# A decoder block on one core: first stage reordered, its barrier removed, softmax sums folded into the exponent

**Trace summary.** One profiled execution on the slowest core, in us unless ns is written; L12 is line 12 of the kernel. 1 busy time (PEld: TensorE's weight loads), 2 busy tenths in 40 slices (PEclk: granted clock), 3 DMA queues, 4 the chain that ended last, 5 costly groups with the idle time before them and its releaser, 6 DMA issues. The chain is left out here.

```text
span 3227.4 us, 45086 instructions
## 1 busy us (share of the span) xinstructions
PE 2676.8 (83%) x13112; PEld 1038.7 (32%) x13160; DVE 2525.0 (78%) x4604; ACT 1469.1 (46%) x2426; POOL 156.2 (5%) x147
## 2 busy tenths in 40 slices
PE   6888989986777746666678799999999549999998
PEld 3443432221111113333334322222224324444443
DVE  5866859999989979999988588898887865444454
ACT  2330023434999989999822145555550011222211
POOL 0000023330000000000000000011110000000000
PEclk9999999995555559999988999999999779999999
DMA  8533112222333323333214533434447310000000
GB/s 283 180 134 111 65 66 91 91 116 98 125 120 121 124 98 99 107 97 105 65 65 134 175 80 97 115 101 107 112 132 270 112 40 27 27 27 26 26 27 27
DMA packets 196502, 324.47 MB, mean 101 GB/s; under 512 B 32281, under 2 KB 118297, under 8 KB 187025
## 3 DMA queue, kind: packets, MB, share of 16 engines
q1 hardware_dynamic: 192160, 306.12, 29.7%
q10 hardware_dynamic: 4208, 16.78, 1.3%
HBM read 192.32 MB, written 130.51 MB: 100 GB/s over the span
## 5 line engine op out<-in xcount | busy, mean ns | idle before, releaser
L1387 DVE TENSOR_REDUCE stats<-bank 128x1024 f32 (+1 forms) x352 | 408.0, 1218 | 65.1 <-PE bank L832 32.7
L1246 ACT ACTIVATE arena<-arena,scale 128x512 bf16<-128x512 int8 x512 | 408.1, 803 | 53.5 <-DVE arena L1625 53.5
L892 PE MATMUL bank<-arena 64*128 64x512 bf16 x512 | 306.4, 605 | 105.0 <-DVE arena L1618 67.0
L1264 ACT ACTIVATE arena<-arena,scale 128x512 f32<-128x512 int8 x512 | 367.0, 802 | 13.1 <-DMA arena<-dq_scr 13.1
L1618 DVE CUSTOM_DVE_ANT_0 arena<-bank,arena,fac 128x512 int8<-128x512 f32 x512 | 349.8, 748 | 23.2 <-PE bank L892 10.0
L1765 DVE TENSOR_REDUCE arena<-bank 128x2 f32<-128x1024 f32 x256 | 312.5, 1223 | 55.4 <-PE bank L984 39.9
L1331 ACT ACTIVATE arena<-bank 128x1024 f32<-128x1024 f32 x256 | 248.0, 1022 | 190.0 <-PE bank L1000 190.0
L1365 ACT ACTIVATE arena<-bank,arena,fac 128x512 f32<-128x512 f32 x128 | 99.5, 777 | 456.4 <-PE bank L1152 456.4
L1234 ACT ACTIVATE arena<-bank,floor_c,fac 128x1024 int8<-128x1024 f32 x96 | 115.6, 1204 | 352.6 <-PE bank L832 302.0
L1028 PE MATMUL bank<-arena 128*32 128x512 f32 x2048 | 270.1, 604 | 0.0
L832 PE MATMUL bank<-arena 128*128 128x512 bf16 x989 | 242.4, 385 | 23.5 <-DVE arena L1560 13.5
(11 more groups left out here) (197 smaller groups left out, 3484.8 us busy)
## 6 DMA issues: line engine op xcount, KB each, us to landing
dq_scr<-arena SPq DMA_DIRECT2D x128, 256.0 KB, 2.0
arena<-dq_scr SPq DMA_DIRECT2D x128, 256.0 KB, 2.7
arena<-half_scr SPq DMA_DIRECT2D x256, 128.0 KB, 2.9
qkv_scr<-arena SPq DMA_DIRECT2D x8, 3072.0 KB, 9.6
arena<-in_x SPq DMA_DIRECT2D x16, 1024.0 KB, 8.1
half_scr<-arena SPq DMA_DIRECT2D x32, 512.0 KB, 4.1
arena<-qkv_scr SPq DMA_DIRECT2D x128, 128.0 KB, 2.2
x_scr<-arena SPq DMA_DIRECT2D x16, 1024.0 KB, 4.3
```

The costliest lines, as they stand in the source:

```text
L892: return mm(dst, qE[r, h // 2, P * t:P * t + P], kE[r, h // 2, :], start=True, stop=True)
L1246: last = A(e_dump[:, NT * (h % 2) + t, :], dq8[:, h % 4, t, :], ACT.Exp, bias=negm_b[:, par, c:c + 1], scale=scale[:, S_DOTS:S_DOTS + 1], ...
L1264: A(eG[:, s % 2, t, :], dqG[:, s % 4, t, :], ACT.Exp, bias=negm_g[:, par, c:c + 1], scale=scale[:, S_DOTS:S_DOTS + 1]).then_inc(S("eG_done ...
L1387: return V.tensor_reduce(dst, src, ax, ALU.max, apply_absolute_value=True)
```

**Starting point.**

| what | value |
|---|---|
| time, median of 3 | 3226.74 us (3224.62 to 3227.4) |
| the profiled execution's own time | 3229.4 us |
| its span | 3227.4 us |
| TensorE, VectorE, ScalarE busy | 83%, 78%, 46% of the span |
| first stage with its barrier, until `qkv_size` starts | 0 to 263.20 us |
| stage of the attention weights, first to last exp (L1264) | 1193.6 to 1602.7 us |
| VectorE, `turned_out` (L1650), 128x2048 out of PSUM | 1218 ns, 128 times |
| VectorE, `pair_peak` (L1387 on the arena), 128x512 f32 | 676 ns |
| VectorE, the chain from row sums to barrier 6 | 1180.83 to 1187.52 us |

**Task.**

```python
h = (x - mu) * rsqrt(var + eps)                      # x (8, 512, 512)
h = h * fq_round(ln_gamma) + fq_round(ln_beta)
qkv = fq_floor(fq_floor(h) @ fq_round(w_qkv))        # 16 heads of 64
dots = fq_floor(einsum('bhnd,bhmd->bhnm', q, k) * temp)
attn = fq_floor(softmax(dots, axis=-1))
out = einsum('bhnm,bhmd->bhnd', attn, v)
...
k2 = key_value @ Wk + bk                             # key_value is ctx_768 (8, 512, 384)
v2 = key_value @ Wv + bv                             # for the cross attention, much later
```

**Change tried.** First stage: the context of batch 0 and Wv are loaded ahead of x, and Wk after Wv has landed. The turning of the context is split from the values (`turn_ctx`, `ctx_turned_out`) and comes ahead of the turning of z, on TensorE and on ScalarE. Barrier 2 is gone: TensorE waits for h and for the evacuation of its banks only; the first two h are loaded as soon as the last z is turned; the peak of h and the first quantisation come ahead of the last batch's bias and key split on VectorE. Attention weights: the logarithm of each row sum, with one Newton step, is subtracted in the exponent, so that one VectorE instruction of 128x2048 floors a whole head where four of 128x512 did; `pair_out` goes from ScalarE to VectorE.

```diff
@@ -47,7 +47,7 @@
 CLIP_FLOOR = float(np.exp(np.float32(-CLIP_SPAN)))
 FLOOR = -0.5 + 2.0 ** -17
 ENGINES = 5
-STAGES = (2, 3, 5, 6, 7, 8, 9, 10, 11, 12, 13)
+STAGES = (3, 5, 6, 7, 8, 9, 10, 11, 12, 13)
 NORM = 2 * NT + 3 + 9
 
 
...
@@ -296,7 +295,10 @@
         negm_b = cE(F32, 2, H * NT)
         sum_b = cE(F32, 2, H * NT)
         e_dump = cE(BF16, 2 * NT, T)
-        floor_row = Carve(max(cD.at, cE.at))(F32, T)
+        cF = Carve(max(cD.at, cE.at))
+        floor_row = cF(F32, T)
+        sum_back = cF(F32, NB * H * NT)
+        log_sum = cF(F32, NB * H * NT)
 
         cG = Carve()
         vG = cG(BF16, 2, NT, INNER)
@@ -305,7 +307,6 @@
         aG = cG(BF16, 2, NT, T)
         aTG = cG(BF16, 2, NT, T)
         negm_g = cG(F32, 2, H * NT)
-        rq_g = cG(F32, 2, H * NT)
         KEPT = NB * PAIRS - PAIRS // 2
         oG = cG(F32, KEPT, T)
         oG_last = vG[:, 0].rearrange("p t n -> p (t n)").bitcast(F32).rearrange("p (a t) -> p a t", t=T)
@@ -415,15 +416,25 @@
 
             def load_ctx(b):
                 sp.dma_start(cx[:, b % 2], tok(ctx_768[b])).then_inc(S(f"c_in{b % 2}"), 16)
+            load_ctx(0)
+            sp.dma_start(Wv_s, chunk(Wv)).then_inc(S("wI_in"), 16)
             load_x(0)
-            load_ctx(0)
-            for dst, src in ((Wv_s, Wv), (Wk_s, Wk)):
-                sp.dma_start(dst, chunk(src)).then_inc(S("wI_in"), 16)
             load_x(1)
+            sp.wait_ge(S("wI_in"), 16)
+            sp.dma_start(Wk_s, chunk(Wk)).then_inc(S("wI_in"), 16)
             with nc.allow_non_contiguous_dma(reason="a column of 512 numbers"):
                 sp.dma_start(bk16, col(bk)).then_inc(S("wI_in"), 16)
             sp.dma_start(bv_s, bv.rearrange("(a n) -> a n", a=1).broadcast_to([P, D])).then_inc(S("wI_in"), 16)
             load_ctx(1)
+
+            def load_h(b):
+                if b >= 2:
+                    sp.wait_ge(S("h8_done"), b - 1)
+                sp.dma_start(hC[:, b % 2], h_scr[b]).then_inc(S(f"h_in{b % 2}"), 16)
+
+            def store_hq(b):
+                sp.wait_ge(S("hq_ready"), b + 1)
+                sp.dma_start(hq_scr[b], hqC[:, b % 2]).then_inc(S(f"hq_stored{b % 2}"), 16)
             for b in range(NB):
                 if b + 2 < NB:
                     sp.wait_ge(S("z_turned"), b * NT + NT)
@@ -432,6 +443,11 @@
                     load_ctx(b + 2)
                 sp.wait_ge(S("h_ready"), b * KC + KC)
                 sp.dma_start(h_scr[b], hB[:, b % 2]).then_inc(S(f"h_stored{b % 2}"), 16)
+                if b == NB - 1:
+                    sp.wait_ge(S("z_turned"), NB * NT)
+                    for n in (0, 1):
+                        sp.wait_ge(S(f"h_stored{n}"), 16)
+                        load_h(n)
                 sp.wait_ge(S("v_ready"), b * NT + NT)
                 for o in range(KC):
                     sp.dma_start(v_scr[b * KC + o], vI[:, :, P * o:P * o + P]).then_inc(S("v_stored"), 16)
@@ -439,23 +455,15 @@
                 for n in (0, 1):
                     sp.dma_start(half_scr[2 + n][b * KC:b * KC + KC].rearrange("o p t -> p o t"), k_halves[:, n]
                                  ).then_inc(S("k_stored"), 16)
-            sp.wait_ge(S("h_stored0"), 16 * NB // 2)
-            sp.wait_ge(S("h_stored1"), 16 * NB // 2)
-            barrier(sp, 2)
-
+            for n in (0, 1):
+                sp.wait_ge(S(f"h_stored{n}"), 16 * NB // 2)
+            for b in range(NB):
+                store_hq(b)
+                if b + 2 < NB:
+                    load_h(b + 2)
 
...
-
-            def load_h(b, par):
-                sp.wait_ge(S("h8_done"), b + 1)
-                sp.dma_start(hC[:, par], at4(h_scr, b)).then_inc(S(f"h_in{par}"), 16)
-
-            def store_hq(b, par):
-                sp.wait_ge(S("hq_ready"), b + 1)
-                hold(sp)
-                sp.dma_start(at4(hq_scr, b), hqC[:, par]).then_inc(S(f"hq_stored{par}"), 16)
-            ahead(sp, load_h, store_hq)
             sp.wait_ge(S("hq_stored0"), 16 + 16 * NB // 2)
             sp.wait_ge(S("hq_stored1"), 16 + 16 * NB // 2)
             sp.wait_ge(S("v_stored"), 64 * NB)
...
@@ -731,7 +739,6 @@
             over_partitions(1, S_GAMMA, S_BETA + 1)
             over_partitions(2, S_WQKV, S_WOUT + 1)
             over_partitions(3, S_H, S_H + 1)
-            barrier(pool, 2)
             over_partitions(4, S_QKV, S_QKV + 1)
...
@@ -794,13 +801,15 @@
                     pe.wait_ge(S("kv_evac"), before + 1)
                 return bank[:, 4 + n % 4, :]
 
-            def ctx_values(b):
+            def turn_ctx(b):
                 pe.wait_ge(S(f"c_in{b % 2}"), 16 * (b // 2) + 16)
                 for k in range(CC):
                     dst = kv_bank(b, k)
                     for t in range(NT):
                         last = nc.tensor.transpose(dst[:, P * t:P * t + P], cx[:, b % 2, t, P * k:P * k + P], ident[:, :])
                     last.then_inc(S("kv_mm"), 1)
+
+            def ctx_values(b):
                 for t in range(NT):
                     dst = kv_bank(b, CC + t)
                     if t == 0:
@@ -815,15 +824,19 @@
                     for k in range(CC):
                         last = mm(dst, Wk_s[:, k, P * o:P * o + P], cxT[:, k, :], start=k == 0, stop=k == CC - 1)
                     last.then_inc(S("kv_mm"), 1)
-            pe.wait_ge(S("wI_in"), 16 * 4)
+            turn_ctx(0)
+            pe.wait_ge(S("wI_in"), 16)
             ctx_values(0)
             turn_z(0)
+            pe.wait_ge(S("wI_in"), 16 * 4)
             ctx_keys(0)
             for b in range(1, NB):
+                turn_ctx(b)
                 turn_z(b)
                 ctx_values(b)
                 ctx_keys(b)
-            barrier(pe, 2)
+            pe.wait_ge(S("h_ready"), NB * KC)
+            pe.wait_ge(S("kv_evac"), NB * UNITS_K)
 
             def qkv_unit(hq, dst, u):
 
...
@@ -1195,16 +1208,17 @@
                     A(hB[:, b % 2, k, :], bank[:, k, :], ACT.Identity, bias=bet[:, k:k + 1], scale=gam[:, k:k + 1]
                       ).then_inc(S("h_ready"), 1)
 
+            def ctx_turned_out(b):
+                for n in range(CC):
+                    act.wait_ge(S("kv_mm"), b * UNITS_K + n + 1)
+                    A(cxT[:, n, :], bank[:, 4 + n % 4, :], ACT.Copy).then_inc(S("kv_evac"), 1)
+
             def values_kept(b):
-                for n in range(CC + NT):
+                for n in range(CC, CC + NT):
                     act.wait_ge(S("kv_mm"), b * UNITS_K + n + 1)
-                    src = bank[:, 4 + n % 4, :]
-                    if n < CC:
-                        A(cxT[:, n, :], src, ACT.Copy).then_inc(S("kv_evac"), 1)
-                    else:
-                        if n == CC and b:
-                            act.wait_ge(S("v_stored"), 64 * b)
-                        A(vI[:, n - CC, :], src, ACT.Copy).then_inc(S("kv_evac"), 1)
+                    if n == CC and b:
+                        act.wait_ge(S("v_stored"), 64 * b)
+                    A(vI[:, n - CC, :], bank[:, 4 + n % 4, :], ACT.Copy).then_inc(S("kv_evac"), 1)
 
             def keys_kept(b):
                 for o in range(KC):
@@ -1214,16 +1228,16 @@
                         act.wait_ge(S("split_done"), (b - 1) * KC + o + 1)
                     A(t32[:, o, :], bank[:, 4 + n % 4, :], ACT.Identity, bias=bk16[:, o:o + 1], scale=HALF
                       ).then_inc(S("kv_evac"), 1)
+            ctx_turned_out(0)
             values_kept(0)
-            act.wait_ge(S("gam_ready"), 1)
             act.wait_ge(S("b16_ready"), 1)
             h_out(0)
             keys_kept(0)
             for b in range(1, NB):
+                ctx_turned_out(b)
                 h_out(b)
                 values_kept(b)
                 keys_kept(b)
-            barrier(act, 2)
             barrier(act, 3)
 
 
@@ -1247,11 +1261,11 @@
                                  scale=scale[:, S_DOTS:S_DOTS + 1], accum_out=sum_b[:, par, c:c + 1])
                     last.then_inc(S("sum_done"), 1)
             batches(act, sums)
+            act.wait_ge(S("rows_kept"), NB)
+            A(log_sum, row_sum[:, :], ACT.Ln).then_inc(S("log_done"), 1)
+            act.wait_ge(S("log_done"), 1)
+            A(sum_back, log_sum, ACT.Exp, scale=-1.0).then_inc(S("log_done"), 1)
             barrier(act, 6)
-
-            def pair_out(b, p):
-                act.wait_ge(S("pvG_mm"), b * H + 16 + 2 * p + 2)
-                A(pair_of_o(b * PAIRS + p), bank[:, 4 + p % 4, :], ACT.Copy).then_inc(S("oG_evac"), 1)
 
             def weigh(b, par):
                 for s in range(H):
@@ -1263,10 +1277,7 @@
                         c = NT * s + t
                         A(eG[:, s % 2, t, :], dqG[:, s % 4, t, :], ACT.Exp, bias=negm_g[:, par, c:c + 1],
                           scale=scale[:, S_DOTS:S_DOTS + 1]).then_inc(S("eG_done"), 1)
-                    if s % 2 and not (is_batch(b, 0) and s < 3):
-                        pair_out(b, (s - 3) // 2)
             through(act, weigh)
-            pair_out(NB, -1)
```

(44 more changed lines are left out.)

**Effect.** Faster: a run takes 2.5% less time than it did.

The changed kernel takes 3145.82 us (median of 4, 3144.11 to 3146.72) against 3225.69 us before: a ratio of 0.9751, 95% interval 0.9734 to 0.9768. The profiled execution's span is 3144.0 us, 83.4 us less.

| mark | before, us | after, us | lead, us |
|---|---|---|---|
| second batch's first turning on TensorE | 49.56 | 45.50 | 4.1 |
| last key matmul's row of the first stage, start | 239.19 | 202.19 | 37.0 |
| products for the size of qkv start | 263.20 | 214.04 | 49.2 |
| score matmuls of the softmax sums start | 762.7 | 711.0 | 51.7 |
| first exp of the attention weights | 1193.6 | 1143.2 | 50.4 |

What follows compares the result with a forecast made beforehand. The prediction took TensorE to bound the first stage, and ScalarE before and VectorE after the change to bound the attention weights. 3226.7 - 46 - 31 gave about 3150 us, range 3124 to 3180.

Steps and rivals of the forecast that it cites:

- The order in the batches: First stage: turning the context first saves 3.1 us idle and 1.7 us slow value matmuls in seven batches, 34 us.
- What VectorE would give back: First stage: VectorE's weight work in the middle batches would give perhaps 4 us back.
- Batch 0: First stage, its first batch: about 2 us gained, as ScalarE still waits for both x before its first evacuation.
- The border: End of first stage: TensorE's 13.54 us idle for h falls to about 1 us, with a warmer clock: 14 us gained.
- The first stage's sum: Whole first stage, gains less what VectorE's weight work gives back: 46 us gained.
- The attention weights: Attention weights: full ScalarE's 6.38 us a pair of heads becomes VectorE's 5.85, 34 us over 64 pairs, 31 net.
- Log and tail: Attention weights: the logarithm's extra VectorE instructions and the longer tail cost 3 us.
- The way to slower: Attention weights: long floor at a 128x2048 reduction's pace, 2.29 us, costs 97 us, giving 3278 us; slower had chance 0.02.

**Why the prediction was right.**

The time forecast was 3150 us, from two terms, 46 us in the first stage and 31 in the attention weights; 3145.82 us was measured. The main cause is the first stage: with it alone changed the kernel took 3177.69 us against 3224.42, 47 of the 80 us. The order of context and z is worth 33 us and the missing barrier with the early quantisation 14 (each put back alone: 3178.41 and 3159.7 us against 3145.82). The other 32 come from the attention weights, where VectorE's pair of heads at 5.84 us took the place of 6.38.

**The order in the batches: right.** The forecast was 3.1 us of idle time and 1.7 us of slow matmuls in each of seven batches. TensorE's idle time in front of the values was 21.8 us before and is 0 after; the seven value rows were 84.6 us together and are 73.2. With the order alone put back the kernel took 3178.41 us. The 1.7 us were read from one batch and hold only as an average: over the seven batches before the change the loss is 11.4 us, 1.6 each, but 0.1 to 3.0 in single ones. That the batch read lay near the mean was luck. Right behind the same gap of 3.1 us the matmuls ran at half the clock in one batch and at the full one in another. In the kernel before, the windows view of two such batches (granted clock third from the end):
```profile
84.60:89.00 4.40, 4.37 (x5) 1.85 (x6) 4.12 (x13) 0.00 (x0) 0.00 (x0) 0.50 0.97 306
...
143.20:153.60 10.40, 10.40 (x25) 4.66 (x26) 9.77 (x26) 1.79 (x3) 0.00 (x0) 1.00 0.60 185
```
The value rows that start at 84.63 and 143.20 us took 13.47 and 10.54 us. After the change the granted clock is 1.00 from 45.50 to 188.70 us, where it was 0.94 over the same six batches.

The Trainium skill, "TensorE: Matmul & The Clock Gate", section on the HAM clock gate, says that the array's clock has two levels, 1.2 and 2.4 GHz, and that activity releases the throttle. The trace agrees as to the levels, with 0.50 and 1.00 of full speed in these two windows, and in that the clock stays at 1.00 where the gaps are gone; which of the equal gaps will cost something it does not show.

**What VectorE would give back: wrong by size.** The forecast took 4 us off because VectorE's quantisation of weights would delay z in the middle batches. The trace after shows one wait of TensorE for z, 0.31 us. VectorE does z of a batch ahead of the bias and the weights of the one before, and that lead was enough. The 4 us had been put in without a row.

**Batch 0: undersized.** 2 us were forecast, 4.1 measured: the values of batch 0 start 2.2 us earlier (ScalarE still waits for x, as forecast: the context is turned by 13.4 us and its first copy starts at 19.10) and take 12.80 us, not 13.59; and batch 1 begins with its context, which does not wait for z, where TensorE waited 0.94 us for z before.

**The border: right.** 14 us were forecast. TensorE waits 1.40 us where it waited 13.54, and the first 62 products take 13.76 us and not 16.15: 12.1 + 2.4. With the barrier and the late load back the kernel took 3159.7 us, 13.9 more.

**The first stage's sum: in part luck.** 46 us were forecast, and with this stage alone changed the medians differ by 46.7. In the traces of before and after, however, the lead is 51.7 us once the next stage has run, as the misses above ask for (4 us not given back, 2 more in batch 0). The profiled execution before was itself 3.7 us over the median; where that lay is not shown, so the close sum does not confirm each term.

**The attention weights: the size right, one step of it wrong.** The forecast called ScalarE full before the change, eight exps and a copy in 6.38 us. It was not: with the copy left on ScalarE but placed a head later, behind the single floor, the copy has next to nothing to wait for (4.4 us in the whole stage) and the pair takes 6.11 us. The other 0.27 us was ScalarE's wait for the values that it was to copy, which the forecast put down as work: before the change, a copy starts 5.89 us after the first of the eight exps ahead of it (1405.41 to 1411.30), with the copy a head later 5.63. ScalarE's timeline before the change shows the visible part of it:
```profile
1404.91 0.60 ACT L1254 ACTIVATE arena<-bank 128x512 f32 x1 [0.18 <-PE bank L920]
1405.41 5.73 ACT L1264 ACTIVATE arena<-arena,scale 128x512 f32<-128x512 int8 x8
1411.30 0.60 ACT L1254 ACTIVATE arena<-bank 128x512 f32 x1 [0.15 <-PE bank L920]
```
The sum came out because the changed pace is VectorE's, and that was priced well: 5.85 us forecast, 5.84 measured. From one start to the next, the floor takes 1.19 us (1.2 forecast), taking the turned weights out 1.13 (1.13), the copy 0.59 (0.6) and the peak 0.59 (0.6). Of the 0.54 us a pair, half is the wait and half is ScalarE's own work.

**The halves of that part need each other, which the forecast did not say.** With the single floor but the copy left at its place on ScalarE, the kernel took 3260.05 us, 34 more than before the change: the floor of a whole head starts only after the fourth exp, the values come later, and ScalarE waits 1.52 us (97.3 / 64) on average at each copy; 6.11 + 1.52 is 7.63 us, where a pair measured 7.65. About a third of that wait is, by an estimate from the rows, TensorE's lower clock in that kernel (0.88 against 1.00), and not the order itself. With the copy moved but four floors kept it took 3190.19 us, and the pair 6.57 us, more than before the change. So each half alone loses: against the kernel with only the first stage changed, 3177.69 us, the first costs 82.4 us and the second 12.5. The copy need not leave ScalarE, though: left there and placed a head later, with the single floor, the kernel took 3156.78 us, 20.9 of the 31.9 us that this stage gives; putting the copy on VectorE is worth the other 11.0. A later copy with the four floors of before was not run.

**Why one long floor is cheaper.** Four floors of 128x512 took 1.67 us a head, one of 128x2048 takes 1.28. The Trainium skill, "VectorE: DVE Perf Modes", section on the TRN2 errata, says that operations on SBUF pay a fixed extra latency per instruction, so that one large tile pays it once and small tiles each time. The trace agrees: 481 ns for 512 columns and 1277 ns for 2048 leave 216 ns that do not grow with the columns ((4 x 481 - 1277) / 3). Neighbouring instructions overlap in part, so what the merge saves is less: 1.67 - 1.28 = 0.39 us a head, 0.13 for each of the three instructions saved.

**Log and tail: 3 us forecast, 3.7 measured.** From the last exp of the sums to the first of the weights 1.3 us were added, from the last of the weights to the output projection 2.4. On ScalarE, the log and its inverse cost two table loads, but VectorE's peak and scale take longer (ScalarE is done at 1132.60 us, VectorE reaches the first use at 1135.28), so only VectorE's three instructions, in place of one, count. What makes the tail 2.4 us longer was not taken apart. The timeline after the change:
```profile
1128.73 1.28 ACT L1265 ACT_TABLE_LOAD   x1
...
1130.67 1.28 ACT L1267 ACT_TABLE_LOAD   x1
1131.97 0.63 ACT L1267 ACTIVATE arena<-arena 128x512 f32<-128x512 f32 x1
...
1135.28 0.69 DVE L1652 TENSOR_TENSOR arena<-arena,row_sum 128x512 f32<-128x512 f32 x1
1136.01 0.69 DVE L1653 SCALAR_TENSOR_TENSOR arena<-arena 128x512 f32<-128x512 f32 x1
1136.74 0.69 DVE L1654 TENSOR_TENSOR neg_m<-neg_m,arena 128x512 f32<-128x512 f32 x1
```

**The way to slower did not come.** It needed the floor of 128x2048 at the pace of a reduction of the same size, 2.29 us in the first stage; it took 1.28.

**What to carry to other kernels.**

Put the short work that the next step of the slowest engine waits for ahead of work that nobody needs yet: turning the context before z cost no instruction and gave 33 us. On an engine with a queue in order, a copy must stand where its data is surely there: the same copy on ScalarE, one head later, made the kernel 103 us faster (3156.78 us against 3260.05). Before two instructions are merged, see what waits for the first part of the result, and who stands behind that wait.

**What the runs showed that was not expected.**

A gap of 3.12 us in front of the same matmuls cost almost nothing beyond itself in some batches and 3 us in others (10.54 to 13.49 us for the same 24, 10.46 without the gap); the batches that lost differed between the kernel before and the one with only the order put back (11.4 and 6.4 us in all). So a clock loss read from one batch is no price for a batch; it takes an average over many.

A busy share of 96.9% on ScalarE did not mean that its work set the pace: 0.27 of 6.38 us was waiting. Only 26 of the 64 copies show a wait in the trace, most of them 0.15 to 0.36 us, and the rest, as far as the rows show, is lost overlap between neighbouring instructions; an experiment in which the copy could not wait was needed to see it.
